# Block order, denominators and maxima of the first attention, and fused operations in the phasor memories of an eight-sublayer kernel

## The edit

In the first attention the query blocks of a pair go from the shortest to the longest. The first pair's maxima come in four parts, one for each query block, and each part has its own transposition and transfer; the first part alone stands ahead of the first item. GpSimd adds up all items of a query block into a tile of its own, and TensorE sums that tile once for each block, where it summed one tile for each group of four items. Six exponential tiles replace eight. In the phasor memories the tiles of angles, cosines, products and memories become joint ones, so that VectorE, ScalarE and GpSimd cover two or four of them with one instruction; the clamps of the angles stay on VectorE; the gates are folded into the output weights; constants, positions and loads are set up within the layer normalization ahead; and the output goes from PSUM to the residual without a copy in SBUF. In the scan two tiles move from SBUF to PSUM, and in the last part of that sublayer the order of operations of two engines changes.

```diff
     HALF = 2 * BANK
 
-    items = [(b, k) for b in range(NB - 1, -1, -1) for k in range(TPB * (b + 1))]
+    items = [(b, k) for b in range(NB) for k in range(TPB * (b + 1))]
     NI = len(items)
...
     NS = PAIRS * NI
-    blocks = [(p, b) for p in range(PAIRS) for b in range(NB - 1, -1, -1)]
+    blocks = [(p, b) for p in range(PAIRS) for b in range(NB)]
 
...
 
+    adds_to = list(itertools.accumulate(int(items[n % NI][1] > 0) for n in range(NS)))
+    read_by = [adds_to[n + (items[n % NI][1] == 0)] for n in range(NS)]
...
-    EARLY = NT - TPB
-    first = ([("q", 0, i) for i in range(2)] + [("k", 0, i) for i in range(2)] + [("max", 0, t, j) for t in range(NT - 1, EARLY - 1, -1) for j in range(NB)]
-             + [("early_row", 0)] + [("V", 0, i) for i in range(2)] + [("suffix", 0, i) for i in range(2)])
-    second = [("max", 0, t, j) for t in range(EARLY - 1, -1, -1) for j in range(t // TPB + 1)] + [("row", 0)]
+    def maxima_of(b):
+
+        return [("max", 0, t, j) for t in range(b * TPB, (b + 1) * TPB) for j in range(b + 1)] + [("part", 0, b)]
+
+    first = ([("q", 0, 0), ("k", 0, 0), ("q", 0, 1), ("k", 0, 1)] + maxima_of(0) + [("V", 0, i) for i in range(2)] + [("suffix", 0, i) for i in range(2)])
+    PARTS_AT = {1: (0, 2), 2: (2, 9), 3: (9, 19)}
     PREP = len(preparing(1))
-    START = 12
-    GROUP = 4
-    PROBS = 2 * GROUP
+    START = 20
+    PROBS = 6
     TAIL = 12
     between = [[] for _ in range(NS + TAIL)]
     behind_pv = [[] for _ in range(NS + TAIL)]
     for p in range(PAIRS):
-        for i, u in enumerate(preparing(p) if p else second):
-            if p == 0:
-                s = i * START // len(second)
-            elif p == 1:
+        if p == 0:
+            for part, (at, to) in PARTS_AT.items():
+                own = maxima_of(part)
+                for i, u in enumerate(own):
+                    between[to if u[0] == "part" else at + i * (to - at) // len(own)].append(u)
+        for i, u in enumerate(preparing(p) if p else []):
+            if p == 1:
                 s = START + i * (NI - 4 - START) // PREP
             else:
                 s = (p - 1) * NI + i * (NI - 4) // PREP
+            if u[0] == "row":
...
 
-                def den(g):
-                    p, (b, k) = g * GROUP // NI, items[g * GROUP % NI]
-                    o = blocks.index((p, b))
-                    pe.wait_ge(S["summed"], (GROUP - 1) * (g + 1))
-                    if k == 0 and o:
+                def den(o):
+                    p, b = blocks[o]
+                    pe.wait_ge(S["summed"], adds_to[p * NI + last_of[b]])
+                    if o:
                         pe.wait_ge(S["den_read"], o)
                     for h in range(2):
                         r = slice(h * DH, (h + 1) * DH)
-                        last = nc.tensor.matmul(psN[r, :], K.ones[:, r], prob[:, g * GROUP % PROBS, h * BANK:(h + 1) * BANK],
-                                                start=(k == 0), stop=(k == TPB * b), skip_group_check=True)
+                        last = nc.tensor.matmul(psN[r, :], K.ones[:, r], psum_of[:, o % 2, h * BANK:(h + 1) * BANK], start=True, stop=True)
                     last.then_inc(S["den_done"], 1)
 
                 def unit(u):
...
                         unit(u)
                     if 0 <= s - 1 < NS:
                         pv(s - 1)
-                    if s >= 6 and (s - 6) % GROUP == 0 and (s - 6) // GROUP < NS // GROUP:
-                        den((s - 6) // GROUP)
+                    if s >= 3 and s - 3 < NS and items[(s - 3) % NI][1] == TPB * (items[(s - 3) % NI][0] + 1) - 1:
+                        den(blocks.index(((s - 3) // NI, items[(s - 3) % NI][0])))
                     for u in behind_pv[s]:
                         unit(u)
...
                     act.wait_ge(S["qk_done"], n + 1)
-                    if n >= PROBS and n % GROUP == 0:
-                        act.wait_ge(S["den_done"], n // GROUP - 1)
-                        act.wait_ge(S["pv_done"], n - GROUP)
+                    if n >= PROBS:
+                        act.wait_ge(S["pv_done"], n - PROBS + 1)
+                        act.wait_ge(S["summed"], read_by[n - PROBS])
...
                     nc.gpsimd.tensor_tensor(cntE[:, o % 2, :], behind[:, cols], e0[:, :], ALU.mult).then_inc(S["weighed"], 1)
 
                 def add_up(n):
-                    g, r, w = n // GROUP, n % GROUP, width(n)
+                    p, (b, k) = n // NI, items[n % NI]
+                    o, w = blocks.index((p, b)), width(n)
                     pool.wait_ge(S["exp_done"], n + 1)
                     if diagonal(n):
                         pool.wait_ge(S["mask_done"], masks_to[n])
-                    if r == 1:
-                        pool.wait_ge(S["pv_done"], n)
+                    total = psum_of[:, o % 2, :].rearrange(two, h=2)
+                    before = total
+                    if k == 1:
+                        if o >= 2:
+                            pool.wait_ge(S["den_done"], o - 1)
+                        if w == BANK:
+                            before = prob[:, (n - 1) % PROBS, :].rearrange(two, h=2)
+                        else:
+                            nc.gpsimd.tensor_copy(psum_of[:, o % 2, :], prob[:, (n - 1) % PROBS, :]).then_inc(S["copied"], 1)
+                            pool.wait_ge(S["copied"], p + 1)
                     else:
-                        pool.wait_ge(S["summed"], n - 1 - g)
-                    to = prob[:, g * GROUP % PROBS, :].rearrange(two, h=2)[:, :, BANK - w:BANK]
-                    nc.gpsimd.tensor_tensor(to, to, prob[:, n % PROBS, :].rearrange(two, h=2)[:, :, 0:w], ALU.add).then_inc(S["summed"], 1)
+                        pool.wait_ge(S["summed"], adds_to[n] - 1)
+                    nc.gpsimd.tensor_tensor(total[:, :, BANK - w:BANK], before[:, :, BANK - w:BANK], prob[:, n % PROBS, :].rearrange(two, h=2)[:, :, 0:w],
+                                            ALU.add).then_inc(S["summed"], 1)
 
                 nc.gpsimd.memset(later[:, NT - 1, :], 0.0).then_inc(S["cleared"], 1)
...
                     b, k = items[s % NI]
-                    if s % GROUP:
+                    if k:
                         add_up(s)
                     if k == 0:
                         weigh(blocks.index((s // NI, b)))
...
                 sync.wait_ge(S["neg_cleared"], 1)
-                for u in [("early_row", 0)] + [("row", p) for p in range(PAIRS)]:
+                for u in [("part", 0, b) for b in range(NB)] + [("row", p) for p in range(1, PAIRS)]:
                     p = u[1]
                     wait_read(sync, u)
                     if p >= 2:
                         sync.wait_ge(S["qk_done"], (p - 1) * NI)
-                    lo = EARLY if u[0] == "early_row" else 0
-                    hi = NT if p or lo else EARLY
+                    lo = 0 if p else u[2] * TPB
+                    hi = NT if p else lo + TPB
                     for h in range(2):
...
+        w_loaded = sp.sem("w_loaded")
+        numbered = sp.sem("numbered")
+
+        def load(sync):
+            sync.dma_start(freq[:, :], W["L2_attn_freqs"]).then_inc(w_loaded, 16)
+            sync.dma_start(wk[:, :], W["L2_attn_Wk"]).then_inc(w_loaded, 16)
+            sync.dma_start(wv[:, :], W["L2_attn_Wv"]).then_inc(w_loaded, 16)
+            sync.dma_start(gate[:, :, :], W["L2_attn_gate"]).then_inc(loaded, 16)
+            sync.dma_start(rs[:, :], W["rsqrt_t"]).then_inc(loaded, 16)
+            sync.dma_start(wo[:, :, :], W["L2_attn_Wo"].rearrange("(c f) n -> f c n", f=P)).then_inc(loaded, 16)
+
+        def number(pool):
+            nc.gpsimd.memset(consts[:, 0:1], ROUND)
+            nc.gpsimd.memset(consts[:, 1:2], float(np.pi / 2))
+            nc.gpsimd.memset(consts[:, 2:3], -ROUND)
+            nc.gpsimd.memset(cs[:, 2:4, 0:1], 0.0)
+            for b in range(NB):
+                nc.gpsimd.iota(posi[:, b, :], pattern=[[1, BANK]], base=b * BANK, channel_multiplier=0).then_inc(numbered, 1)
+            for b in range(NB):
+                pool.wait_ge(numbered, b + 1)
+                nc.gpsimd.tensor_copy(pos[:, b * BANK:(b + 1) * BANK], posi[:, b, :])
+
...
+                act.wait_ge(S["ang_pos"], n + 1)
+                act.wait_ge(S["ang_key"], n + 1)
+                nc.scalar.activation(turns[:, :, blocks[b]], ang[:, :, blocks[b]], ACT.Identity, scale=float(1 / (2 * np.pi)),
+                                     bias=consts[:, 0:1]).then_inc(S["rounded"], 1)
+                act.wait_ge(S["rounded"], n + 1)
+                nc.scalar.activation(turns[:, :, blocks[b]], turns[:, :, blocks[b]], ACT.Identity, bias=consts[:, 2:3]).then_inc(S["turned"], 1)
...
+                act.wait_ge(S["red3"], n + 1)
+                nc.scalar.activation(turns[:, :, blocks[b]], ang[:, :, blocks[b]], ACT.Abs).then_inc(S["abs_done"], 1)
+                nc.scalar.activation(cs[:, 1:4:2, shifted(b)], ang[:, :, blocks[b]], ACT.Sin).then_inc(S["trig_done"], 1)
```

(130 more changed lines are left out.)

259 lines of the change are left out of this document (83 added, 176 removed).

## The computation

```python
x = x + attn0(layernorm(x), ...)        # causal softmax attention; scores are multiplied by the
                                        # causal mask (masked ones count as 0 in the softmax)
...
# sublayer 5: cumulative phasor memories over t tokens
k = exp(1j * (x @ Wk) * 10);  v = x @ Wv
rotors = exp(1j * t * freqs);  k_shifted = roll(k, 1 token)
out_pos   = real(cumsum(v * rotors)          * conj(rotors)) / sqrt(t)
out_assoc = real(cumsum(v * conj(k_shifted)) * k)            / sqrt(t)
out = (out_pos * gate0 + out_assoc * gate1) @ Wo
...
# sublayer 7: convolution, state-space scan in 16 chunks, gated RMS norm, projection,
# y / sqrt(1 + y*y), a second projection
```

## Where the time went without the edit

| | before |
|---|---|
| time, median of 3 runs | 3826.22 us (3824.67 to 3832.25) |
| profiled execution, its own time | 3822.87 us |
| its span | 3821.2 us |
| busy: PE, PEld | 3211.0 us (84%), 1754.9 us (46%) |
| busy: DVE, ACT, POOL | 2394.6 us (63%), 1759.5 us (46%), 1701.4 us (45%) |
| mean granted TensorE clock | 0.928 of full speed |

### Its profile

How to read it: one execution, slowest core, us unless ns; L and a number is a source line. 1 busy time by engine, 2 the same in 40 slices (tenths; PEclk the granted TensorE clock), 3 DMA queues, 4 the chain that set the end, 5 groups by cost and what they waited for, 6 DMA issues and landing times. The chain is left out here.

```text
span 3821.2 us, 52698 instructions
## 1 busy us (share of the span) xinstructions
PE 3211.0 (84%) x19831; PEld 1754.9 (46%) x19863; DVE 2394.6 (63%) x4031; ACT 1759.5 (46%) x3025; POOL 1701.4 (45%) x1274
## 2 busy tenths in 40 slices
PE   5999999999996798949988997666479778798898
PEld 3333333333333398822214332455347457445566
DVE  6776667667635698863124444999777576687212
ACT  2233233233335476648883223877267366323332
POOL 3456555555672587742213443444363253255000
PEclk9999999999998899969998998788789989898899
DMA  1000000000000000000001000000000100000100
GB/s 43 1 1 1 1 1 1 1 1 1 1 1 25 1 2 1 1 5 2 1 1 53 1 1 17 1 1 1 35 1 2 41 1 8 30 6 1 46 1 11
DMA packets 23514, 33.30 MB, mean 9 GB/s; under 512 B 9530, under 2 KB 19492, under 8 KB 22308
## 3 DMA queue, kind: packets, MB, share of 16 engines
q1 hardware_dynamic: 23268, 30.02, 2.4%
HBM read 28.24 MB, written 1.05 MB: 8 GB/s over the span
## 5 line engine op out<-in xcount | busy, mean ns | idle before, releaser
L492 ACT ACTIVATE prob<-ring 128x1024 f32<-128x1024 f32 (+1 forms) x320 | 286.9, 896 | 670.2 <-PE ring L389 670.2
L557 POOL TENSOR_TENSOR prob<-prob 128x1024 f32<-128x1024 f32 (+3 forms) x240 | 467.1, 1946 | 261.5 <-PE outs L405 153.8
L649 DVE TENSOR_REDUCE bank_max<-ring 128x2 f32<-128x1024 f32 (+1 forms) x320 | 337.9, 1062 | 120.6 <-PE ring L450 114.6
L386 PE MATMUL ring<-q,k 64*128 64x512 f32 (+3 forms) x1280 | 314.6, 569 | 5.6 <-DVE bank_max L649 3.3
L405 PE MATMUL outs<-prob,v 128*64 128x512 f32 (+3 forms) x1280 | 305.5, 556 | 3.4 <-POOL prob L586 2.8
L1424 ACT ACTIVATE prob<-scores 128x1024 f32<-128x1024 f32 (+3 forms) x320 | 266.1, 894 | 42.6 <-PE scores L1365 42.4
L1122 PE MATMUL weights<-diag_rz,picked 128*128 128x128 f32 x2048 | 241.9, 279 | 39.7 <-ACT diag_rz L1032 23.5
L1004 POOL TENSOR_TENSOR all_sums<-sim_tile 128x1024 f32<-128x1024 f32 x128 | 247.9, 1967 | 60.2 <-DVE picked L1088 36.0
L2012 PE MATMUL y<-wo,prod 128*128 128x128 f32 x1024 | 170.4, 344 | 109.6 <-DVE prod L2112 109.6
L1122 PEld LDWEIGHTS weights<-diag_rz,picked 128*128 128x128 f32 x2048 | 235.8, 194 | 44.7 <-ACT diag_rz L1032 23.9
L2012 PEld LDWEIGHTS y<-wo,prod 128*128 128x128 f32 x1024 | 164.3, 256 | 134.3 <-DVE prod L2112 134.3
(11 more groups left out here) (513 smaller groups left out, 7265.6 us busy)
## 6 DMA issues: line engine op xcount, KB each, us to landing
rope_tables<-const_xpos SPq DMA_DIRECT2D x2, 2048.0 KB, 7.3
w_all<-in_L_ffn_W SPq DMA_DIRECT2D x2, 2048.0 KB, 11.4
taps_of_channel<-in_l_taps SPq DMA_DIRECT2D x1, 2048.0 KB, 7.3
w_all<-in_L_ffn_Wd SPq DMA_DIRECT2D x1, 1728.0 KB, 14.8
w_all<-in_L_ffn_Wg SPq DMA_DIRECT2D x1, 1584.0 KB, 7.2
w_all<-in_L_ffn_Wu SPq DMA_DIRECT2D x1, 1584.0 KB, 11.1
wqkv<-in_L_ffn_wqkv SPq DMA_DIRECT2D x2, 768.0 KB, 9.5
X<-in_L_attn_resid_pre SPq DMA_DIRECT2D x1, 1024.0 KB, 4.7
```

The source lines that it names most:

```text
L386: nc.tensor.matmul(ps[:, h * BANK:h * BANK + w], k32[r, p % 2, k * P:(k + 1) * P], q32[r, p % 2, cols], start=True, stop=False)
L492: nc.scalar.activation(prob[:, n % PROBS, :].rearrange(two, h=2)[:, :, 0:w], ring(("qk", n)).rearrange(two, h=2)[:, :, 0:w], ACT.Exp).then ...
L557: nc.gpsimd.tensor_tensor(to, to, prob[:, n % PROBS, :].rearrange(two, h=2)[:, :, 0:w], ALU.add).then_inc(S["summed"], 1)
L649: nc.vector.tensor_reduce(bmax[:, :, t, j], both[:, :, 0:w], axis=AX_X, op=ALU.max).then_inc(S["dve_used"], 1)
```

## On the chip

Run time went down by 1.5%.

The changed kernel takes 3770.76 us (median of 4 runs, 3767.56 to 3778.66) against 3827.44 us before on the same chips: a ratio of 0.9854, with a 95% interval of 0.9835 to 0.9872. The profiled execution took 3769.54 us, its span is 3767.7 us.

The account below looks back on a forecast made before the run. TensorE was taken to bound the first attention, VectorE the phasor memories. About 35 us from the attention, 10 from memory steps and 10 from setup and copies sum to 55 us less: 3774 us, between 3735 and 3812.

Parts of the forecast that it names:

- The attention, forecast at 35 us: First attention, where TensorE sets the pace: denominators, GpSimd's additions and the start together give about 35 us.
- The term that opened the sum: First attention: one denominator sum per query block leaves 128 of 320 products and saves 49 us of TensorE.
- GpSimd "can take" the additions in seven pairs: First attention: half-busy GpSimd can take 48 more additions of 2.4 us, about 115 us, in seven pairs.
- GpSimd leading in the last pair, about 12 us given back: Last pair: TensorE has no maxima to prepare, GpSimd may lead; with tighter buffers about 12 us are given back.
- The start, forecast at nil: Attention's start: some 6 us less waiting for maxima, but two more parts each repeat a wait like 4.21 us: nil.
- The memories, forecast at 20 us: Phasor memories: joined operations save 0.2 to 0.4 us a step, 10 us in all; setup and last copies another 10.
- The scan and the last part, forecast at nil: State-space sublayer: the scan's tiles and the reordered norm were put at nil.
- The strongest way to the other side: Attention: GpSimd, also masking, falls behind each pair; its 115 us show on TensorE, about 3870 us; slower: chance 0.10.

## Looking back

### Why the prediction was right in sum and wrong in its parts

The prediction gave 3774 us and 55 us of gain; 3770.76 us and 56.7 us were measured. (55 us from the 3826.22 us on record would be 3771 us, not 3774.) The two profiled executions differ by 53.4 us: 26.3 us of it come from the first attention, where TensorE has fewer denominator products and meets the hand-over to the next pair later, and 21.7 us from the phasor memories. Read from them, the prediction's terms, one by one:

- **The attention, forecast at 35 us, gave 26.3 us.** The term that opened the sum was right: one denominator sum for each query block takes 46 us from TensorE (9.59 to 3.83 us a pair of heads, for eight pairs; forecast 49). The step that failed is the next one, that what is taken from the busiest engine comes off the end. At the end of each pair the next pair's maxima go from VectorE's reductions through six small operations, a transposition, a copy and a transfer to the next pair's first product. The shorter TensorE stream reaches that chain sooner, waits longer, and is granted the lower clock behind the wait. With only the new denominators, in the old order, the attention was 8.1 us shorter, not 46. In the six middle pairs, 8.0 of the 34.5 us freed were kept: TensorE's idle time grew by 4.8 us, and its busy time fell by 12.8 us only. The granted clock was at 0.50 for some 6.8 us at each of the six hand-overs, where before the change it was at 0.5 for 3.4 us at three of them; half of the difference, an estimate of 15 us, is work done at the lower clock. So more was lost to the clock than to the waits themselves.
- **What made the gain is the combination.** The new order with the old denominators gives 11 to 12 us: the attention ends at 1140.1 us with the transposition of the rows five items ahead of the next pair, as before, at 1139.1 us with it three items ahead, and at 1151.1 us before the change. The new denominators on top of it, with the transposition five items ahead, give it all back (1150.9 us; TensorE waits 4.24 us a pair for the transposition). Two lines that place the transposition two items later return 26.1 us (1124.8 us). The prediction did not price the order beyond the start and did not mention the place at all. Whether the later place would do as much in the old order was not run. The 2.2 us a pair of the order itself are idle time: with old denominators and old place TensorE is busy for 784.8 us in the six pairs, 784.1 before the change, and idle for 8.1 instead of 22.3. Why the order does it was not separated; the old order has eight masked, mostly short items at a pair's end, the new one four, which fits the wait at the transposition (2.26 us before, 1.21 us with the old denominators and the old place), but that is argued.
- **GpSimd "can take" the additions in seven pairs: half right.** It had the time, but in the new order its long additions hold VectorE's small operations, which its busy share doesn't show: the row chain went from 2.1 to 7.7 us. What this costs a pair was shown only in part: in a kernel that cuts five of its additions a pair short and so leaves out part of the sums, the chain took 1.6 us and the wait at the transposition vanished, but 2.06 us came back as a wait for the transfer, and a pair gained 0.6 us.
- **GpSimd leading in the last pair, about 12 us given back: right, and near in size.** TensorE waited 10.2 us for masks there, where it had waited 1.9 us before the change, and in a kernel that cuts the additions of this pair short it took 99.7 instead of 110.1 us.
- **The start, forecast at nil: right in size, not in its reason.** The first item comes 14.4 us earlier and the first pair is 10.1 us longer, which leaves 4.3 us, less than the first pair's own share of the denominators (5.8 us). The prediction let two more parts each repeat a wait of 4.21 us; of the three later parts one waited (3.7 us). What takes the lead back is work that moved from ahead of the first item into the first pair, where TensorE is busy for 149.8 us instead of 142.5.
- **The memories, forecast at 20 us, gave 21.7 us**: 8.7 us up to their first product, from the setup, 7.7 us from the steps (0.26 us each, 0.43 in every fourth, with one step 2.9 us longer while GpSimd folds the gates into the weights), 5.3 us from the end. This is read from the two traces; no run put a part of it back.
- **The scan and the last part, forecast at nil, moved both ways.** With two tiles in PSUM the scan is 7.6 us shorter: one VectorE addition of 0.34 us had been held 1.99 us a chunk by a 2.03 us GpSimd operation; with the tiles put back in SBUF (and TensorE's wait that goes with them) the 94 us returned. The new order of the part behind it costs 5.4 us: VectorE waits 1.45 us ahead of a reciprocal, and with the old order alone put back the reciprocals stand 4.02 us apart instead of 5.56.

The strongest way to the other side named GpSimd's masks ahead of the value products in every pair; in the changed kernel they cost 11.6 us of waiting in all, nearly all of it in the last pair. With the new denominators in the old order they cost 16.4 us, and in the new order with the transposition five items ahead 20.7 us, so this fear came true in part, in kernels that were not the one forecast.

That the errors cancelled is luck. The attention fell 8.7 us short, and gains that were not forecast made up for most of it: 2.2 us in the scan and the part behind it, 1.7 us in the memories, and some 3 us in stretches that the change does not touch, which is no more than their scatter.

### What to carry to other kernels

When work is taken from the busiest engine, look for the next fixed chain that it must meet (here the hand-over from one pair to the next) and price the wait there, with the clock that falls behind it; moving the meeting point by two items was worth more than half of the freed time. Work moved to GpSimd is not free even when GpSimd is idle: list the small VectorE operations that lie under it, and ask which of them end a chain. Where such an operation could read one of its two inputs from PSUM, it got out of GpSimd's way here; then look which operation with both inputs in SBUF comes under GpSimd in its place, since that took 0.98 of the 1.64 us back.

### What the runs showed of the hardware

- VectorE operations of 0.18 us on 32 columns took 2.0 to 2.4 us under GpSimd additions of 2.35 us that had started ahead of them. Casts from bf16 to f32 in the same chain kept their 0.18 us where they started ahead of the next addition; the one that started under an addition (changed kernel, 80.94 us) took 1.16 us. An addition with one input in PSUM took 0.34 us under a GpSimd operation of 1.9 us; with both inputs in SBUF its like took 1.99 us. GpSimd is held in turn: its 0.61 us product in the scan took 1.74 us beside a VectorE product with both inputs in SBUF.
- After a wait of 2.27 us TensorE was granted 0.52 of its clock for 3.5 us, between stretches at 1.00, at five of six hand-overs of the changed kernel (at the sixth the clock fell behind a second wait, of 1.93 us); after waits of 2.25 us before the change, at three of six. In the kernel with the old denominators and the new order, with waits of 1.2 to 1.5 us there, the six pairs ran at 1.00.
- One VectorE instruction on 1024 columns in place of two on 512 gained nothing where the next one waits for its end (1.26 us to the next start against twice 0.60 us).
